# Own-keys attention of one layer rebuilt on 32-row head slots, in a four-layer kernel on eight cores

**Profiler page.** How to read it: one execution, slowest core, us unless ns; L and a number is a source line. 1 busy time by engine, 2 the same in 40 slices (tenths; PEclk the granted TensorE clock), 3 DMA queues, 4 the chain that set the end, 5 groups by cost and what they waited for, 6 DMA issues and landing times. The chain is left out here.

```text
span 913.7 us, 15511 instructions; the slowest of 8 cores (908.1 to 913.7 us)
## 1 busy us (share of the span) xinstructions
PE 805.2 (88%) x5634; PEld 474.7 (52%) x5634; DVE 500.7 (55%) x989; ACT 442.5 (48%) x951; POOL 197.8 (22%) x392
## 2 busy tenths in 40 slices
PE   6998999999989998998788988989888899679886
PEld 5554643333344444444445466656656566456663
DVE  5566488888353788885877633135344314341622
ACT  1221358888855677771267852106707120580450
POOL 1003355665250010010766310010010001001000
PEclk9998999999985799999999989999999998699997
DMA  7500000000000000000700003020052315000000
GB/s 184 133 1 1 0 2 2 3 1 2 2 0 1 2 1 1 1 1 1 253 1 2 1 1 114 0 92 1 1 170 83 128 26 151 11 1 1 1 1 14
DMA packets 10441, 31.80 MB, mean 35 GB/s; under 512 B 2816, under 2 KB 6432, under 8 KB 9728
## 3 DMA queue, kind: packets, MB, share of 16 engines
q1 hardware_dynamic: 9792, 29.34, 10.3%
q10 hardware_dynamic: 576, 1.48, 0.6%
HBM read 30.48 MB, written 0.33 MB: 34 GB/s over the span
## 5 line engine op out<-in xcount | busy, mean ns | idle before, releaser
L1750 DVE TENSOR_REDUCE max_all<-units 128x4 f32<-128x1024 f32 (+1 forms) x120 | 143.9, 1200 | 25.4 <-PE units L1584 13.9
L1720 ACT ACTIVATE l0s_statistics_E<-units,scalars 128x512 f32<-128x512 f32 x160 | 105.3, 690 | 20.5 <-PE units L1601 19.3
L2060 ACT ACTIVATE l0s_apply_E<-units,scalars 128x1024 f32<-128x1024 f32 x80 | 87.7, 1115 | 30.2 <-PE units L1950 29.8
L2148 DVE TENSOR_SCALAR l0s_apply_E_int<-l0s_apply_E 128x1024 bf16<-128x1024 f32 x80 | 57.7, 722 | 37.9 <-ACT l0s_apply_E L2060 36.0
L1601 PE MATMUL units<-l0s_statistics_shifted,arena 32*128 32x256 bf16 x320 | 59.5, 271 | 9.0 <-ACT l0s_statistics_E L1720 8.9
L1200 PE MATMUL units<-l0s_wqkv_sb,project_turned 128*128 128x320 f32 x192 | 59.8, 455 | 2.5 <-DVE project_turned L1032 1.4
L1720 ACT ACTIVATE l0c_statistics_E<-units,scalars 120x512 f32<-120x512 f32 x80 | 50.5, 685 | 22.5 <-PE units L1598 22.4
L1614 PE MATMUL units<-l0s_statistics_E,l0s_statistics_ones 128*32 128x256 f32 x640 | 50.9, 391 | 0.7 <-ACT l0s_statistics_E L1720 0.4
L1200 PEld LDWEIGHTS units<-l0s_wqkv_sb,project_turned 128*128 128x128 f32 x192 | 35.6, 196 | 22.2 <-issue 8.2
L538 ACT ACTIVATE arena<-units,l_bias 128x104 f32<-128x104 f32 (+2 forms) x112 | 36.6, 390 | 15.1 <-DVE l_bias L595 15.1
L169 PE MATMUL units<-ident_sb 128*128 128x128 f32 x228 | 31.8, 293 | 12.3 <-DMA ident_sb<-in_ident 4.4
(11 more groups left out here) (392 smaller groups left out, 1632.7 us busy)
## 6 DMA issues: line engine op xcount, KB each, us to landing
arena<-in_l0f_w SPq DMA_DIRECT2D x1, 3840.0 KB, 14.6
weights<-in_l1f_w SPq DMA_DIRECT2D x1, 3840.0 KB, 15.0
x_sb<-in_x SPq DMA_DIRECT2D x1, 1600.0 KB, 14.0
arena<-in_l0f_w SPq DMA_DIRECT2D x1, 1600.0 KB, 17.8
weights<-in_l1f_w SPq DMA_DIRECT2D x1, 1600.0 KB, 18.1
arena<-in_l_wo SPq DMA_DIRECT2D x1, 1600.0 KB, 8.6
l0s_wqkv_sb<-in_l0s_wqkv ACTq DMA_DIRECT2D x3, 480.0 KB, 9.1
x_sb<-in_x SPq DMA_DIRECT2D x3, 320.0 KB, 4.5
```

The costliest lines, as they stand in the source:

```text
L1720: nc.scalar.activation(E[0:key_parts, m % E_UNITS, 0:cols], exp_bank(m)[0:key_parts, 0:cols], ACT.Exp, scale=S[0:key_parts, SCORE:SCORE + ...
L1750: nc.vector.tensor_reduce(G.max_all[:, i * HALVES:(i + 1) * HALVES, AT_ONCE * p:AT_ONCE * (p + 1)] .rearrange("p t h -> p h t"), scores_of ...
L2060: nc.scalar.activation(E[0:kk, n % BUFFERS], unit(n)[0:kk, :, 0:KT * N], ACT.Exp, scale=S[0:kk, SCORE:SCORE + 1]).then_inc(exp_ready.sem, 1)
L2148: nc.vector.tensor_scalar(E_int[0:kk, n % BUFFERS].rearrange("p a n -> p (a n)"), E[0:kk, n % BUFFERS].rearrange("p a n -> p (a n)"), MAGI ...
```

**Timings so far.**

| | us |
|---|---|
| median of 3 runs (lowest, highest) | 918.23 (915.53, 976.02) |
| the profiled execution's own time | 915.52 |
| its span, slowest core (all cores 908.1 to 913.7) | 913.7 |
| PE busy over the span | 805.2 |
| DVE busy | 500.7 |
| ACT busy | 442.5 |
| POOL busy | 197.8 |
| phase of the second block's self attention | 601.7 to 671.0 |

**Reference program.**

```python
def _attn(x, ctx, wq, wk, wv, wo, bo, heads):
    ...
    q = (x @ wq).reshape(b, n, heads, dh).transpose(0, 2, 1, 3)
    k = (ctx @ wk).reshape(b, j, heads, dh).transpose(0, 2, 1, 3)
    v = (ctx @ wv).reshape(b, j, heads, dh).transpose(0, 2, 1, 3)
    sim = jnp.einsum('bhid,bhjd->bhij', q, k) * scale
    a = jax.nn.softmax(sim, axis=-1)
    out = jnp.einsum('bhij,bhjd->bhid', a, v)
    out = out.transpose(0, 2, 1, 3).reshape(b, n, heads * dh)
    return out @ wo + bo
h1 = _ln(x, n1_g, n1_b)
x = _attn(h1, h1, q1, k1, v1, o1_w, o1_b, heads) + x
```

**Modification.** The phase is replaced by `own_slots_phase`. Each head gets a slot of 32 rows, four heads to a tile and five tiles, for keys and queries; rows 16 to 31 of a slot come from zero weight columns. The keys get a one in row 16 of each slot. A first score pass (queries in the partitions) gives row maxima on VectorE; their negatives are written to row 16 of each slot, turned, and added to the queries, so that a second score pass (keys in the partitions) gives scores less their maxima. ScalarE takes the exponential of these directly, and the result is the moving operand of the value product; a column of ones in the values gives the sums. Products, sums and outputs are turned, divided on VectorE, turned back and projected with three tiles instead of five. The masked key copies are gone. The score products of pairs 0 to 3 and their maxima stand between the projections. The kernel names slots' tile positions by hand (`tile_position=(r, 0)`), and pairs of the second pass come in the order 1, 0, 3, 2, ..., four steps behind the first pass.

```diff
+class SlotHeads:
...
+    def tensor_largest(self, pe, j, place):
+        for t in range(HALVES):
+            last = self.P.nc.tensor.transpose(place[:, t * 128:(t + 1) * 128], self.largest[:, t, j, :],
+                                              self.P.G.ident[:, :])
+        last.then_inc(self.largest_turned, 1)
+    def vector_shift(self, v, j, place):
+        v.wait_ge(self.largest_turned, j + 1)
+        self.P.nc.vector.tensor_tensor(self.shiftedT[:, j, :], self.qT[:, j, :], place, ALU.add) \
+            .then_inc(self.shifted, 1)
+    def tensor_outs(self, pe, j, places):
+        pe.wait_ge(self.sums_read, j + 1)
+        for s, place in enumerate(places):
+            for t in range(HALVES):
+                last = self.P.nc.tensor.transpose(place[:, t * 128:(t + 1) * 128],
+                                                  self.sums_and_outs[:, j, s, t * 128:(t + 1) * 128],
+                                                  self.P.G.ident[:, :])
+        last.then_inc(self.outs_turned, 1)
...
+    def vector_outs(self, v, j, places):
+        nc, h0, h1 = self.P.nc, j * PER_TILE, (j + 1) * PER_TILE
+        v.wait_ge(self.outs_turned, j + 1)
+        by_slot = [place.rearrange("p (t c s) -> p t c s", t=HALVES, s=SLOT) for place in places]
+        for s, slots in enumerate(by_slot):
+            last = nc.vector.reciprocal(self.inverse[:, s, :, h0:h1], slots[:, :, :, ROW])
+        last.then_inc(self.inverse_ready, 1)
+        v.wait_ge(self.inverse_ready, j + 1)
+        for s, slots in enumerate(by_slot):
+            last = nc.vector.tensor_tensor(
+                self.outs[:, s, :, h0 * DH:h1 * DH].rearrange("p t (c d) -> p t c d", d=DH), slots[:, :, :, 0:DH],
+                self.inverse[:, s, :, h0:h1].rearrange("p t (c o) -> p t c o", o=1)
+                .broadcast_to([128, HALVES, PER_TILE, DH]), ALU.mult)
+        last.then_inc(self.normed, 1)
...
+SLOT_LAG = 4
+def own_slots_phase(nc, G, name, scale):
...
+        key_place = lambda j: bank(place_of(j)[0], place_of(j)[1], place_of(j)[1] + N)
+        query_place = lambda j: bank(place_of(j)[0] + 1, place_of(j)[1], place_of(j)[1] + N)
+        largest_place = lambda j: bank(7, 0, N) if j else bank(5, N, 2 * N)
+        sums_place = bank(7, N, 2 * N)
+        outs_place = lambda j: [bank(j % 4, 0, N)]
+        rows_place = lambda k: bank(1 + k, 0, N)
+        order = [p + 1 - 2 * (p % 2) for p in range(PAIRS)]
+        exp_number = {2 * p + a: 2 * n + a for n, p in enumerate(order) for a in range(2)}
+        exp_bank = lambda e: 4 + e % 3
+        STEPS = range(SLOT_LAG, PAIRS + SLOT_LAG)
+        pairs_at = lambda s: (s if s < PAIRS else None, order[s - SLOT_LAG])
+        summed_at = {2 * j + 7: j for j in range(QT - 1)}
+        turned_at = {11: 0, 12: 1, 13: 2}
+        largest_at = {4: 1, 6: 2, 8: 3, 10: 4}
...
+                nc.gpsimd.memset(S.largest[:, :, :, :], 0.0).then_inc(S.zeroed, 1)
+                norm.gpsimd(g, 0)
+                nc.gpsimd.memset(S.V[:, :, :, :], 0.0).then_inc(S.values_zeroed, 1)
+                g.wait_ge(S.values_zeroed, 1)
+                nc.gpsimd.memset(S.V[:, :, :, DH:DH + 1], 1.0).then_inc(S.values_zeroed, 1)
+                g.wait_ge(*norm.xn_ready.at(0, HALVES))
+                S.gpsimd_bias(bo)
...
+                def project(w, place, j, first):
+                    for k in range(2):
+                        nc.tensor.matmul(place, w[:, k, j * 128:(j + 1) * 128], norm.turned[:, 0, k, :],
+                                         start=first and k == 0, stop=False, skip_group_check=True)
+                def tails(j):
+                    for w, place, r in ((wk, key_place(j), 0), (wq, query_place(j), TAIL)):
+                        last = nc.tensor.matmul(place, w[r:r + TAIL, 2, j * 128:(j + 1) * 128],
+                                                norm.turned[r:r + TAIL, 0, 2, :], start=False, stop=True,
+                                                tile_position=(r, 0), skip_group_check=True)
+                    return last
+                def values():
+                    for t in range(HALVES):
+                        for k in range(2):
+                            nc.tensor.matmul(bank(6 + t, 0, C), norm.channels(0, k, t), wv[:, k, :],
+                                             start=k == 0, stop=False)
+                    for t in range(HALVES):
+                        r = t * TAIL
+                        last = nc.tensor.matmul(bank(6 + t, 0, C), norm.channels(0, 2, t, r), wv[r:r + TAIL, 2, :],
+                                                start=False, stop=True, tile_position=(r, 0))
+                    last.then_inc(projected, 1)
+                def wait_scores(p):
+                    if p >= 2:
+                        pe.wait_ge(S.max_ready, p - 1)
+                def scores(p, t):
+                    for a in range(2):
+                        j, r = slot_rows_of(2 * p + a)
+                        last = nc.tensor.matmul(bank(p % 2 * 2 + a, t * N, (t + 1) * N),
+                                                S.qT[r:r + SLOT, j, t * 128:(t + 1) * 128], S.kT[r:r + SLOT, j, :],
+                                                start=True, stop=True, tile_position=(r, 0), skip_group_check=True)
+                    if t == HALVES - 1:
+                        last.then_inc(S.scores_ready, 1)
+                def wait_shifted(p):
+                    pe.wait_ge(S.shifted, p // 2 + 1)
+                    e = exp_number[2 * p + 1]
+                    if e >= 3:
+                        pe.wait_ge(S.exp_ready, e - 2)
+                def shifted_scores(p, k):
+                    for a in range(2):
+                        h = 2 * p + a
+                        j, r = slot_rows_of(h)
+                        last = nc.tensor.matmul(bank(exp_bank(exp_number[h]), k * N, (k + 1) * N),
+                                                S.kT[r:r + SLOT, j, k * 128:(k + 1) * 128],
+                                                S.shiftedT[r:r + SLOT, j, :], start=True, stop=True,
+                                                tile_position=(r, 0), skip_group_check=True)
+                    if k == 1:
+                        last.then_inc(S.turned_scores, 1)
+                def sums_and_outs(j):
+                    pe.wait_ge(S.exp_ready, PER_TILE * (j + 1))
+                    pe.wait_ge(S.shifted, min(j + 3, QT))
+                    if j >= 1:
+                        pe.wait_ge(S.sums_read, j)
+                    else:
+                        pe.wait_ge(S.values_zeroed, 2)
+                    for k in range(2):
+                        for c in range(PER_TILE):
+                            r = c * SLOT
+                            last = nc.tensor.matmul(sums_place[r:r + SLOT, :], S.V[:, k, j * PER_TILE + c, :],
+                                                    S.E[:, j % 2, c, k * N:(k + 1) * N], start=k == 0, stop=k == 1,
+                                                    skip_group_check=True)
+                    last.then_inc(S.summed, 1)
+                P.warm_bank(pe, 0, WARM_SLOTS)
+                P.wait_loads(pe)
+                norm.transpose(pe, 0, (0, 1), turned_bank).then_inc(norm.turned_in_psum.sem, 1)
+                norm.transpose(pe, 0, (2,), tail_bank).then_inc(norm.turned_in_psum.sem, 1)
+                P.warm_bank(pe, 0, WARM_SLOTS_TURNED)
+                pe.wait_ge(*norm.turned_ready.at(0, 2))
+                for w, place in ((wk, key_place), (wq, query_place)):
+                    for j in range(2):
+                        project(w, place(j), j, j == 0)
+                tails(0)
+                tails(1).then_inc(projected, 1)
+                for j in range(2, 4):
+                    project(wk, key_place(j), j, j == 2)
+                pe.wait_ge(keys_copied, 1)
+                pe.wait_ge(queries_copied, 1)
+                for p in range(2):
+                    for t in range(HALVES):
+                        scores(p, t)
+                for j in range(2, 4):
+                    project(wq, query_place(j), j, j == 2)
+                tails(2)
+                tails(3).then_inc(projected, 1)
+                pe.wait_ge(S.max_ready, 2)
+                S.tensor_largest(pe, 0, largest_place(0))
+                for t in range(HALVES):
+                    scores(2, t)
+                pe.wait_ge(S.shifted, 1)
+                for w, place in ((wk, key_place), (wq, query_place)):
+                    project(w, place(4), 4, True)
+                tails(4).then_inc(projected, 1)
+                wait_scores(3)
+                for t in range(HALVES):
+                    scores(3, t)
+                pe.wait_ge(later_queries_copied, 1)
+                values()
+                pe.wait_ge(later_queries_copied, 2)
+                for s in STEPS:
+                    p, q = pairs_at(s)
+                    if p is not None:
+                        wait_scores(p)
+                        scores(p, 0)
```

(225 more changed lines are left out.)

**After the run.** Change in run time: -1.3%.

The median fell from 916.88 us to 904.74 us (4 runs each, lowest 915.49 and 902.73). The ratio of the two is 0.9866, with a 95% interval of 0.9844 to 0.9887: 12.3 us less, 10.4 to 14.3. This is faster by 1.3%, inside the 2% band. Of the four executions before, one of 976.02 us was a slow run, and the ratio compares the fast runs alone. The profiled execution took 905.74 us, its span on the slowest core 903.4 us.

What follows compares the result with a forecast made beforehand. It took the pair loop to be bound by TensorE, busy 35.7 of 39.0 us, with ScalarE nearly full. Terms -15, +3.5, +3, about +1 and -2 gave -9.5 us, from about 916 to 906.5 us, range 898 to 915.

Steps and rivals of the forecast that it cites:

- Two score passes in 1.0 to 1.3 us, because four row groups go side by side.: Pair loop: both score passes of 32-row products take about 1.0 to 1.3 us a pair instead of 1.9.
- ScalarE is nearly full as well.: Pair loop before the change: ScalarE, with its sum readouts, is nearly full beside TensorE, 3.9 us a pair.
- The value products as they are.: Pair loop: the value products stay unchanged by the change, while the turning of exponentials goes.
- 2.4 us a pair, -15 us.: Pair loop: estimated 2.4 us a pair, 24 us in place of 39, so -15 us.
- ScalarE falls to two exponentials of 0.72 us.: Pair loop: ScalarE does two exponentials of 0.72 us and half a copy, instead of four of 0.48 us.
- Projections 60 slots at 0.29 us, +3.5, and +3 for the first four pairs.: Projections: some 60 pass slots at 0.29 us instead of 48, +3.5 us; first four pairs' score products among them, +3.
- The first transposes about 1 us later: Start of the phase: eight more warming products push the first transposes back by about 1 us.
- the last stretch -2: Last stretch, 11.3 us: 12 output passes instead of 20 but a longer chain of turns and copies, -2 us.
- It all lies on the path.: Whole phase: the -9.5 us counts fully, since stages run one after another and following stages' weights are loaded ahead.
- The other side: Pair loop: fp32 32-row products do not overlap, 3.9 us a pair, loop keeps 39 us or more, kernel about 924 us.

**Why the prediction was right, and where its steps missed.**

The prediction was 906.5 us with a range of 898 to 915; 904.74 us was measured. Direction, range and main mechanism held. Several of its terms did not, and their errors partly cancelled, so the closeness of the number is in part luck.

The main cause of the 12 us: TensorE is busy in nearly all of this phase, and its busy time there fell from 63.4 to 51.2 us, while the phase fell from 69.3 to 55.1 us on every core. Turning the exponentials cost 10.5 us and is gone (4.4 us of new turns replace it); the value products fell from 10.6 to 5.4 us; and the score products, twice as many, took 17.4 us instead of 19.4, since products of 32 rows overlap. This last point is what the change stands on: with the same products contracted over 128 rows they took 37.3 us, the phase 72.8 us and the kernel 920.89 us, 0.45% slower than before. The shares of the turns and of the value products are read from busy times; no run changed either alone.

- **"Two score passes in 1.0 to 1.3 us, because four row groups go side by side."** The overlap held, the size only at its best. In one step the sixteen passes of both pairs ran from 637.50 to 638.65 us; eight passes of one pair alone take 1.13 us, and eight of 119 rows took 1.99. But the six steps with both passes averaged 1.57 us, as the second pass often had to wait for an exponential to free its PSUM bank, and over all ten pairs it was 1.74 us. The prediction took the overlap from bf16 products of the first layer; it holds for fp32. With the pair order left plain, so that only two groups share the array, the phase grew by 3.0 us, and the kernel's median was 916.09 us, with a clock loss on some cores whose place stays open. The Trainium skill, "TensorE: Matmul & The Clock Gate", Part 3 on packing small matmuls, says that matmuls in distinct row groups run concurrently. These traces agree, with the 1.15 us for sixteen passes in four groups.
- **"ScalarE is nearly full as well."** This failed, and the prediction's own row showed it: ScalarE was busy 27.74 of the loop's 39.0 us. Four exponentials start 0.45 us apart, as each readout of a sum overlaps the next exponential, and the copy of the turned rows takes 1.04 us: about 2.84 of the 3.79 us from one pair's score products to the next one's (lines in the last section). With the exponentials halved in number and the sums dropped, the kernel before kept its 3.79 us a pair. With 32-row score products it went to 3.08 us.
- **"The value products as they are."** This failed. Four heads write side by side into one bank instead of two, and 16 passes take the 1.07 us that 8 took: 5.2 us less than the prediction counted.
- **"2.4 us a pair, -15 us."** The pair loop took 21.5 us instead of 24, -17.5 us. The value products gave 5.2 us more than counted. Against that stood the score passes, slower than priced, and the turns of maxima and outputs, 4.4 us in the phase, which the prediction names nowhere in its loop.
- **"ScalarE falls to two exponentials of 0.72 us."** They took 1.08 us together, not 1.44. This is not off the path: in steps without value products, 1.91 to 1.96 us long, the next second pass waits for the first of the two exponentials.
- **"Projections 60 slots at 0.29 us, +3.5, and +3 for the first four pairs."** The second part was 3.4 us. The first was mis-sized: about 15.4 us over 62 slots is 0.25 us a slot. A full pass of 256 columns took 0.24 us (9.7 us over 40), where passes of 256 columns before averaged 0.28 (10.07 us over 36), with a 64-row product behind every two of 128 rows. Why they are cheaper now was not separated. The stretch grew by 4.9 us, not 6.5.
- **"The first transposes about 1 us later"** and **"the last stretch -2":** +1.1 and -2.7 us. Whether the added warming products or a slowed VectorE instruction (below) delayed the transposes was not separated; the first ended at 607.4 us, the normalised rows of the first half were there at 607.3.
- **"It all lies on the path."** The phase kept all of its 14.2 us. The next phase gave back 0.6 us (47.4 to 48.0 us on most cores), with a granted clock of 0.50 just behind the new phase, where it was 1.00 before. Why the clock fell is open: with the first maxima put behind the projections, the last stretch was as thin (TensorE busy 6.21 of 8.10 us), yet the clock behind it was 1.00 and the next phase took 47.4 to 47.5 us. What is left between 13.6 us and the measured 12.3 lies within the interval.
- **The other side**, fp32 products of 32 rows that do not overlap, was priced at 924 us. The kernel with 128-row products, which takes the overlap away, measured 920.89.

The place of the first maxima amid the projections was worth more than a filled gap. With them put behind the projections the phase took 6.9 to 7.9 us more, of which 2.7 us (on the core read) are the later start of the loop; the rest came with a granted clock of 0.50 for 13.1 us.

**What to carry to other kernels.**

Price an attention loop by the engine whose groups leave no gap in the timeline of one step, not by adding mean durations or the busy times of two groups: instructions that overlap on their engine count less than their sum. Then look for the round trip behind it: once TensorE's work had shrunk, by the trace a second pass that waited for a bank to be read held the steps at 1.91 us or more. Short-contraction products are worth a second score pass when neighbours in the instruction stream differ in row group, and value products should fill all four column groups. Keep TensorE busy through fill stretches: a gap there can be paid twice, once as waiting and once as a lower clock behind it.

**What the runs showed of the hardware.**

The clock came back late. With the first maxima behind the projections, on core 0, TensorE was busy without a gap from 629.1 to 642.2 us and stayed at 1.2 GHz all that time; its score groups of two took 0.64 to 0.80 us instead of 0.38 to 0.48. In the kernel before with 32-row score products the clock fell at the start of the loop, where TensorE first waited for exponentials: 0.60 and 0.71 in two stretches of 5 us on core 0, and 1.00 throughout in the kernel before. The small clock loss behind the new phase, on the slowest core (stretch, its length, TensorE busy; the granted clock is the third figure from the end):

```profile
658.60:660.00 1.40, 1.38 (x7) 1.40 (x8) 1.31 (x6) 0.00 (x0) 0.61 (x1) 0.60 0.00 0
660.00:661.50 1.50, 1.50 (x9) 1.50 (x8) 0.68 (x3) 0.00 (x0) 1.03 (x2) 0.50 0.16 42
```

A sum's readout overlaps the next exponential. In the kernel before, each exponential has a readout of 0.21 us of its own, yet the exponentials start 0.45 us apart, less than their own 0.47 us (core 3):

```profile
640.40 0.47 ACT L538 ACTIVATE arena<-units,l1s_bias 128x256 f32<-128x256 f32 x1
640.75 0.21 ACT L538 ACTIVATION_READ_ACCUMULATOR arena<-units,l1s_bias 128x1 f32 x1
640.85 0.48 ACT L538 ACTIVATE arena<-units,l1s_bias 128x256 f32<-128x256 f32 x1
...
641.30 1.04 ACT L553 ACTIVATE arena<-units 128x1024 f32<-128x1024 f32 x1
```

A GpSimd memset slowed VectorE. The same normalising instruction, SBUF to SBUF in fp32, took 1.25 us beside a memset and 0.43 us without one (core 5 of the kernel after):

```profile
605.73 1.16 POOL L2340 MEMSET l1s_V<- 128x1280 f32 x1
605.82 1.25 DVE L283 TENSOR_SCALAR l1s_xn<-x_sb,l1s_mv,l1s_rstd 128x320 f32<-128x320 f32 x1 [0.83 <-POOL l1s_rstd L295]
...
607.21 0.43 DVE L283 TENSOR_SCALAR l1s_xn<-x_sb,l1s_mv,l1s_rstd 128x320 f32<-128x320 f32 x1
```

The Trainium skill, "SBUF — State Buffer", section "SBUF: two separate sides", says that the two engines share a port pair and that one blocks the other for a whole instruction. The trace agrees in part: the slowed instruction ends 0.18 us behind the memset, which is less than the 0.43 us it takes alone, so by these records it was not held up for the whole memset.
